# First pass of a fused two-layer gated attention kernel: the bias add of the feed-forward products moved from VectorE to GpSimd

## What was changed

GpSimd does the bias add of the pair of products, at the end of its odd step behind V and ahead of the sum for the eight-bit grid. VectorE waits for it in the even step, where it made the sum itself.

```diff
@@ gpsimd, step_a
                     else:
                         v_ins.then_inc(v_made, 1)
+                if odd and live(-7):
+
+                    pool.wait_ge(y_out, 1)
+                    pool.sem_inc(y_out, -1)
+                    y = a_y[(k - 7) // 2 % 2]
+                    nc.gpsimd.tensor_tensor(y, y, f8_bias_bc[:, :].rearrange("p (b n) -> p b n", b=1)
+                                            .broadcast_to([P, 2, D]), ALU.add).then_inc(y_biased, 1)
                 if odd and live(-5):
 
                     pool.wait_ge(grid_made, 1)
@@ vector, step_a
                 if not odd and live(-8):
 
-                    vec.wait_ge(y_out, 1)
-                    vec.sem_inc(y_out, -1)
-                    n_y = mine(v.tensor_tensor(y, y, f8_bias_bc[:, :].rearrange("p (b n) -> p b n", b=1)
-                                               .broadcast_to([P, 2, D]), ALU.add))
+                    vec.wait_ge(y_biased, 1)
+                    vec.sem_inc(y_biased, -1)
                 if live(-3):
                     vec.wait_ge(x_added, 1)
                     vec.sem_inc(x_added, -1)
                     n_bn = mine(v.bn_stats(st6f[:, :], xs(i - 3)))
                 if not odd and live(-8):
-                    settle(n_y)
                     v.scalar_tensor_tensor(xs2(i - 8), y.rearrange("p b n -> p (b n)"), gate[:, 2:3],
                                            xs2(i - 8), ALU.mult, ALU.add).then_inc(y_used, 1)
```

More of the change, by code:

```diff
@@ L214, in build @@
         y_out = sem("y_out")
+        y_biased = sem("y_biased")
         attn_x = sem("attn_x")
```

## The computation

```python
x = x + tanh(g_xattn[0]) * L0_xattn(layernorm(x), ctx, ctx)       # 16 heads, softmax
x = x + tanh(g_ffn[0])   * L0_ffn(layernorm(x))                   # first pass ends here
x = x + tanh(g_xattn[1]) * L1_xattn(layernorm(x), ctx, ctx, mask)
x = x + tanh(g_ffn[1])   * L1_ffn(layernorm(x))

def L0_ffn(x):                           # x: 128 blocks of (128, 256)
    x_q = (x.astype(bf16).astype(f32) / s_in).astype(float8_e4m3fn)
    k_q = (kernel.astype(f32) / s_k).astype(float8_e4m3fn)
    y = dot(x_q.astype(f32), k_q.astype(f32)) * (s_in * s_k)
    return y.astype(bf16) + bias         # bias: (256,) bf16
```

## Baseline

| | before |
|---|---|
| median of 3 runs | 2464.26 us (2459.34 to 2464.36) |
| profiled execution, its own time | 2460.99 us |
| its span | 2459.2 us |
| TensorE matmul busy (share of span) | 2168.4 us (88%) |
| VectorE busy | 1611.5 us (66%) |
| ScalarE busy | 1430.5 us (58%) |
| GpSimd busy | 1129.2 us (46%) |

### Its profile

The page is one execution under the profiler, slowest core; times in us unless marked ns, Lnnn a source line. Parts: engine busy times, 40 slices in busy tenths (PEclk is TensorE's granted clock), DMA queues, the critical chain, the costliest instruction groups (busy, mean ns, idle before and its releaser), DMA issues. The chain is left out here.

```text
span 2459.2 us, 74014 instructions
## 1 busy us (share of the span) xinstructions
PE 2168.4 (88%) x25884; PEld 1537.5 (63%) x25884; DVE 1611.5 (66%) x3702; ACT 1430.5 (58%) x2375; POOL 1129.2 (46%) x1905
## 2 busy tenths in 40 slices
PE   3888888888888859999999999999999999999957
PEld 2666666666666547667666766666666666666635
DVE  4888888888888845555555555555554555555569
ACT  1788787887877734444444444544544444544469
POOL 2666666666666633433343343434333433434320
PEclk6999999999999979999999999999999999999989
DMA  2111111111111000000000000000000000000025
GB/s 70 45 40 43 40 41 43 40 41 42 39 43 43 15 21 21 21 18 21 18 21 18 19 20 18 21 18 21 17 21 18 21 18 18 21 18 21 4 85 189
DMA packets 95564, 80.56 MB, mean 33 GB/s; under 512 B 11392, under 2 KB 95360, under 8 KB 95360
## 3 DMA queue, kind: packets, MB, share of 16 engines
q1 hardware_dynamic: 95360, 77.44, 10.4%
HBM read 60.63 MB, written 16.78 MB: 31 GB/s over the span
## 5 line engine op out<-in xcount | busy, mean ns | idle before, releaser
L553 ACT ACTIVATE probs<-bank_exp 128x1024 f32<-128x1024 f32 x512 | 523.8, 1023 | 679.0 <-ACTq L552 679.0
L787 DVE TENSOR_REDUCE a_nmax<-bank_max 128x8 f32<-128x1024 f32 x512 | 625.7, 1222 | 330.9 <-DVEq L786 326.2
L1044 PE MATMUL bank_max<-UM,U 32*128 32x256 f32 x4096 | 588.7, 405 | 4.6 <-PEq L1079 2.5
L1051 PE MATMUL bank_exp<-UM,U 32*128 32x256 f32 x4096 | 531.1, 377 | 0.0
L510 POOL TENSOR_TENSOR ff_y<-ff_y,gamma_bc 128x256 f32<-128x256 f32 x128 | 92.8, 725 | 804.8 <-POOLq L509 804.8
L1068 PE MATMUL bank_o<-probs,V 128*17 128x128 f32 x8192 | 324.2, 275 | 127.4 <-PEq L1064 126.9
L1051 PEld LDWEIGHTS bank_exp<-UM,U 32*128 32x128 f32 x4096 | 391.9, 185 | 0.6
L1068 PEld LDWEIGHTS bank_o<-probs,V 128*17 128x17 f32 x8192 | 187.7, 96 | 275.7 <-issue 275.3
L1044 PEld LDWEIGHTS bank_max<-UM,U 32*128 32x128 f32 x4096 | 354.3, 186 | 8.6 <-issue 7.9
L1165 PE MATMUL bank_t<-spare,wT 128*128 128x128 f32 x2048 | 259.1, 280 | 0.9 <-PEq L1162 0.9
L1165 PEld LDWEIGHTS bank_t<-spare,wT 128*128 128x128 f32 x2048 | 241.3, 194 | 1.6 <-issue 1.6
(11 more groups left out here) (163 smaller groups left out, 4151.6 us busy)
## 6 DMA issues: line engine op xcount, KB each, us to landing
ctx<-in_ctx SPq DMA_DIRECT2D x256, 128.0 KB, 2.1
X<-in_x SPq DMA_DIRECT2D x128, 128.0 KB, 2.1
out_y<-X SPq DMA_DIRECT2D x64, 256.0 KB, 2.1
ff_qq<-in_mask_BxSxS_ik SPq DMA_DIRECT2D x128, 64.0 KB, 1.8
X<-in_L_xattn_Wq SPq DMA_DIRECT2D x1, 256.0 KB, 2.7
X<-in_L_xattn_Wk SPq DMA_DIRECT2D x1, 256.0 KB, 3.1
X<-in_L_xattn_Wv SPq DMA_DIRECT2D x1, 256.0 KB, 3.8
X<-in_L_xattn_Wo SPq DMA_DIRECT2D x1, 256.0 KB, 4.2
```

What stands on the lines that cost most here:

```text
L553: nc.scalar.activation(a_probs[n], exp_pair[:, :, :, :].rearrange("p i h t -> p (i h) t"), ACT.Exp, scale=SCALE).then_inc(probs_made, 1)
L787: return v.tensor_reduce(a_nmax[:, k2, n * H // 2:(n + 1) * H // 2], max_pair[:, :, :, :].rearrange("p i h t -> p (i h) t"), axis=AX.X, op ...
L1044: last = mm(max_pair[:, r % 2, 2 * c:2 * c + 2, :], U[now][32 * r:32 * r + 32, c, :], UM[now][32 * r:32 * r + 32, DC + c, :, :], start=not ...
L1051: last = mm(exp_pair[:, r % 2, 2 * c:2 * c + 2, :], U[before][32 * r:32 * r + 32, DC + c, :], UM[before][32 * r:32 * r + 32, c, :, :], sta ...
```

## Timing with the edit

The kernel now needs 0.81% more time.

| | before | after |
|---|---|---|
| median | 2462.01 us (2458.25 to 2464.36, 6 runs) | 2481.88 us (2479.87 to 2482.52, 6 runs) |
| ratio after / before | | 1.0081, 95% interval 1.0068 to 1.0093 |
| profiled execution, its span | 2459.2 us | 2478.8 us |
| VectorE busy | 1611.5 us | 1635.2 us |
| GpSimd busy | 1129.2 us | 1182.1 us |

The kernel is 19.9 us slower, or 0.31 us for each of the 64 pairs. VectorE lost 64 adds of 0.41 us and is nevertheless busy for 23.7 us more.

The account below looks back on a forecast made before the run. The prediction took first-pass steps as bound by TensorE and ScalarE in turn. About 0.3 us per pair, 19 us over 64 pairs, was cut to 0.17 us, 11 us in all: likeliest 2475 us, between 2461 and 2486.

Parts of the forecast that it names:

- VectorE's lost add: Even step: the 0.41 us add VectorE loses once per pair shortens nothing that sets the end; about 0.
- the add fits into GpSimd's own gap: Between V and the grid sum: GpSimd's added add, 1.27 us in float32, fits the 2.23 us gap; GpSimd is not late.
- the add collides with VectorE: In GpSimd's gap: VectorE's grid operations lie there too and may wait for the shared way into SBUF until the add ends.
- Which operation is held up: End of odd step: the first grid operation, at 413.86, waits until about 414.62, making VectorE 0.76 us late.
- nearly 0.6: VectorE's next maximum: after 0.18 us of idle time is used, it ends nearly 0.6 us late, and the scores' refill moves equally.
- The chain in full: From the held-up VectorE over maximum and refill to the exponential: about 0.3 us left per pair, 19 us over 64 pairs.
- the collision may be partial: Caution on VectorE's wait for GpSimd's add: some 0.17 us is taken per pair, 11 us in all.
- The slack behind the refill: Even step: the end of the scores' refill has some 0.3 us in hand before the exponential of the second half.

## Looking back

### Why the time went up, and where the prediction stood

**The main cause.** GpSimd's add of 512 elements a partition (1.15 us) runs where VectorE ends its odd step, and holds up one VectorE operation beside it until it ends. In 35 of 46 pairs that is a subtraction of 16 elements a partition for the softmax shift (the small difference), which went from 0.21 to 1.19 us. The maximum that VectorE takes at the start of the even step starts 0.61 us late, and TensorE's refill of the scores waits for it. The exponential of the second half, on ScalarE, had 0.31 us in hand behind the refill; the other 0.30 us lengthen each of the 64 pairs: 19 us, against 19.9 measured (2462.01 to 2481.88 us, ratio 1.0081). Two runs carry it from either side: with four elements raised to a power in place of the add, which occupies GpSimd for 1.29 us but moves hardly any data, the small difference took 0.22 us and the kernel 2464.44 us, ratio 0.9997 to the kernel before; with no add anywhere and VectorE alone made equally late by work that nobody reads, the ratio was 1.0074 (1.0056 to 1.0092).

**That VectorE's lost add is worth about nothing** held. With the add removed from both engines the kernel took 2463.16 us, ratio 0.9991 (0.9981 to 1.0001), so a gain of up to 0.2% is not excluded.

**That the add fits into GpSimd's own gap** held: the gap was 2.23 us, and 1.61 us of idle time are left after the add, because the next sum waits for the later grid. That sum does start 0.87 us later against the even step's start, behind VectorE's late grid, in the runs with VectorE alone made late too. The way from the maximum over the refill to the exponential accounts for the loss without it.

**That the add collides with VectorE** held, and the sign for it was rightly read from the profile of before: VectorE's cast of 16 elements took 0.52 us where it ran beside a GpSimd add and ended 0.06 us behind that add. The Trainium skill ("SBUF — State Buffer", "SBUF: two separate sides") says that VectorE and GpSimd take a common pair of ports as an exclusive lock for the whole instruction, and counts VectorE operations with two SBUF inputs among those that need it against a GpSimd operation that reads SBUF. For the add, the trace agrees: the victim in most pairs was a two-input operation, and it ended within 0.1 us of the add's end. For the power of 4 elements, which reads SBUF too, it does not: the same two-input operation took 0.23 us beside 1.29 us of it, and the measurement decides. What VectorE waits for in the add is thus not shown by a run; that the add holds it up is.

**Which operation is held up** was named wrongly. The prediction said the first grid operation, at 0.76 us; it was mostly the small difference ahead of it, which starts only 0.05 us behind the add and so waits for nearly all of it, 0.98 us. The prediction's own numbers pointed there: the small difference started at 413.61 us before, inside the span from 413.35 to 414.62 us that it gave to the new add. The grid operation is the victim in the remaining pairs. VectorE was thus about 0.9 us late at its grid operations, not 0.76. That changed little at the maximum: 0.61 us late where "nearly 0.6" was forecast. Besides the 0.18 us that VectorE idled ahead of the maximum, another 0.12 us went, because the grid operations and the maximum followed each other more closely (the maximum now starts 0.09 us before the recorded end of the last grid operation). So the agreement at the maximum is in part luck: an error of 0.15 us and one of 0.12 us offset each other.

**The sum.** The chain in full gave 0.3 us a pair and 19 us, which is what was measured. The prediction then took only 0.17 us a pair, 11 us in all, "because the collision may be partial". That was the term mis-sized: the collision is whole on average, since one victim or the other is there (by their means from 200 to 800 us, the small difference of the odd step is 0.74 us longer a pair and the first grid operation 0.17 us, 0.91 in all), and the likeliest time of 2475 us fell 7 us short of 2481.88. The measured time lies inside the range, 2461 to 2486 us.

**The slack behind the refill**, read as 0.3 us, was right, and it explains two more numbers. With the bias added to one block only, GpSimd's add took 0.70 us, the maximum was 0.09 us late on average and 0.33 us at most, and the time was 2464.43 us, ratio 0.9996. With VectorE's maximum made 0.43 us late without GpSimd, the kernel lost 0.13 us a pair (ratio 1.0033, 1.0018 to 1.0048), where 0.43 less 0.31 gives 0.12.

### What to carry to other kernels

Before moving an elementwise operation from VectorE to a gap on GpSimd, look at what VectorE runs in that gap: GpSimd can have time for the operation while VectorE has none to wait for it, and a VectorE operation of 0.2 us then took as long here as the GpSimd operation beside it. Then follow the lateness to the next place where VectorE releases another engine, and subtract the slack there: here TensorE's idle time before the refill of the scores was 0.17 us a pair, 0.28 us cost nothing, and 0.82 us cost 0.3. The whole sum of this chain, 19 us, came nearer to the 19.9 us measured than the 11 us taken by way of caution; a doubt about one step belongs in the range.

### What the runs showed of the hardware

- A GpSimd operation can last long and not hold up VectorE: beside a power of 4 elements a partition (1.29 us), VectorE's two-input difference took 0.23 us and its 512-element grid operation 0.49 us, against 0.21 and 0.49 us in the kernel before. So the length of the instruction alone does not hold VectorE up; whether VectorE waits for a short part of such an operation was not tried.
- Who is held up depends on some hundredths of a microsecond. The small difference took 0.72 us when it started 0.04 us behind the one-block add, and 0.22 us when it started 0.02 us behind it; in the second case the grid operation behind it took 0.75 us instead of 0.49. In both kernels with an add on GpSimd, every small difference that started 0.04 us or more behind the add and beside it was held up, and none that started 0.03 us or less behind it, or ahead of it.
- The hold-up went the other way round in the kernel before. There GpSimd's scaling of V took 0.72 us in the even step, where it started 0.03 us behind VectorE's bias add, and 0.47 us in the odd step. With the bias add left out on both engines, it took 0.48 us in the even step too:

```profile
407.18 0.72 POOL L459 TENSOR_SCALAR V<-ctx,gate 128x256 f32<-128x256 f32 x1
```

```profile
407.93 0.48 POOL L460 TENSOR_SCALAR V<-ctx,gate 128x256 f32<-128x256 f32 x1
```

- GpSimd's bfloat16 add of 512 elements took 1.15 us, its float32 add of the same size 1.27 us; the add of 256 bfloat16 elements took 0.70 us on average.
